# Two-layer graph kernel: x1 transposed by DMA transfers of its 16 bit halves in place of TensorE, with another head and tail

### Which function is being tuned?

```python
# x, adj: (64, 128, 128) float32; every batch element is independent
A_hat = adj + I;  d = (rowsum(A_hat) + 1e-6) ** -0.5
x1 = layernorm(x + relu((d * A_hat * d) @ x @ W.T + b))            # layer 0

hi = x1 @ W1[:128];  hj = x1 @ W1[128:]                             # needs x1 transposed
h  = relu(hi[:, i, None, :] + hj[:, None, j, :] + b1)               # (64, 128, 128, 128)
y  = layernorm(h @ W2 + b2) * gamma + beta
out = layernorm(x1 + einsum('bij,bijh->bih', adj, y))
```

### Which lines change?

In iterations that prepare elements 2 to 64, the transpose of x1 leaves TensorE. GpSimd copies x1 into two planes of 16 bit (the low and the high halves of each float), behind its variance of the first half; SyncE issues one transposing DMA transfer per plane, SBUF to SBUF; ScalarE interleaves the two transposed planes into `x1t` at p = 10, as a copy of 16 bit words. GpSimd's copy of x1 into `nodes` comes right behind the split, ahead of two of its sums. The first element is still transposed on TensorE.

In the head, each first transfer has a semaphore of its own, so that a step waits for its own data; x1's parts of element 1 go partly from GpSimd to VectorE, and the filler matmuls (`warm`) read `z` and are placed otherwise. In the tail, the statistics and weights of the last half of element 64 are done in two quarters (the first on GpSimd, the second on VectorE), the last two pairs are moved out of PSUM by single groups, part of element 63's end comes later, and 16 filler matmuls go.

```diff
@@ sync
+            def transpose_x1(s):
+                before = s - 1 if isinstance(s, int) else sy.snap(sy.to_reg(s - 1))
+                sy.wait_ge(filled, N_FILLED)
+                sy.wait_ge(x1_split, before)
+
+                sy.wait_ge(x1t_moved, before)
+                for k in range(2):
+                    sy.dma_start(halves_t[:, k, :], halves[:, k, :], transpose=True).then_inc(halves_in, 16)
...
             with sy.Fori(1, BATCH - SLOTS + 1) as s:
                 at = slot(sy, s)
+                transpose_x1(s + 2)
                 store(s, at)
@@ gpsimd
+            def split_x1(s, first):
+                moved = 0 if first else gp.snap(gp.to_reg((s - 2) * 32)) if not isinstance(s, int) else (s - 2) * 32
+                ready = s if isinstance(s, int) else gp.snap(gp.to_reg(s))
+                gp.wait_ge(filled, N_FILLED)
+                gp.wait_ge(x1_ready, ready)
+                if not first:
+
+                    gp.wait_ge(halves_in, moved)
+                gp.tensor_copy(halves[:, :, :], x1s[:, :].bitcast(u16).rearrange("n (f k) -> n k f", k=2)).then_inc(x1_split, 1)
...
                 raw_variance(s, 0)
                 variance(s, 0)
+                if not last:
+                    split_x1(s + 1, first)
+                    keep_x1(s + 1, ahead)
                 add_uv(s, 5, first)
-                if not last:
-                    keep_x1(s + 1, ahead)
                 add_uv(s, 6, first)
...
@@ vector, tail
-            ve.wait_ge(a_moved, BATCH * PAIRS)
-            for part in range(4):
-                take_stats(PAIRS - 1, part)
-
-            k, n0 = half_no(BATCH, 1), HALFN
+            for half in range(2):
+                ve.wait_ge(a_moved, BATCH * PAIRS + 1 + half)
+                take_stats(PAIRS - 1, 2 * half)
+                take_stats(PAIRS - 1, 2 * half + 1)
+
+            k, n0, m0 = half_no(BATCH, 1) + 1, HALFN + LASTN, LASTN
@@ scalar
+            def join_x1t(s):
+                ac.wait_ge(halves_in, (s - 1) * 32)
+                ac.activation(x1t[:, :].bitcast(u16).rearrange("f (n k) -> f k n", k=2), halves_t[:, :, :], ACT.Copy).then_inc(x1t_moved, 1)
...
                     if p == 10 and not last:
-                        move_x1t(s + 1)
+                        join_x1t(s + 1)
...
-            for dst, src in ((ident[:, :], ident_in), (w0t[:, :], w0_t),
-                             (b0r[:, :], b0.unsqueeze(0).broadcast_to([N, F])),
-                             (w1a[:, :], w1[0:F, :]), (w1b[:, :], w1[F:2 * F, :]), (b1c[:, :], b1.unsqueeze(1))):
-                ac.dma_start(dst, src).then_inc(consts_l0, 16)
+            ac.dma_start(adjt[:, 1, :], adj_t[0, :, :]).then_inc(adjt_first, 16)
+            ac.dma_start(ident[:, :], ident_in).then_inc(ident_in_place, 16)
+            ac.dma_start(w0t[:, :], w0_t).then_inc(w0t_in, 16)
+            for dst, src in ((w1a[:, :], w1[0:F, :]), (w1b[:, :], w1[F:2 * F, :]), (b1c[:, :], b1.unsqueeze(1))):
+                ac.dma_start(dst, src).then_inc(w1_in, 16)
@@ tensor
-                    if p == PE_TRANSPOSE and not last:
-                        transpose_x1(s + 1)
...
-            pe.wait_ge(a_moved, BATCH * PAIRS - 2)
-            for step in range(1, STEPS // 2):
-                contract(BATCH, step)
-            warm(16, TURN[PAIRS - 3])
-            for step in range(STEPS // 2, STEPS):
+            for step in range(1, STEPS - 1):
                 contract(BATCH, step)
             sum_weights(BATCH)
+            contract(BATCH, STEPS - 1)
```

More of the change, by code:

```diff
@@ L7, in gnn_two_layer_kernel @@
     fp32 = mybir.dt.float32
+    u16 = mybir.dt.uint16
     ALU = mybir.AluOpType
@@ L54, in gnn_two_layer_kernel, with sb @@
     with ctx:
-        def sb(name, shape):
-            return ctx.enter_context(nc.sbuf_tensor(name, shape, fp32))
+        def sb(name, shape, dtype=fp32):
+            return ctx.enter_context(nc.sbuf_tensor(name, shape, dtype))
         def pb(name, shape):
@@ L106, in gnn_two_layer_kernel @@
         x1t = sb("x1t", [F, N])
+        halves = sb("halves", [N, 2, F], u16)
+        halves_t = sb("halves_t", [F, 2, N], u16)
         uv = sb("uv", [HID, 2, 2, N])
@@ L174, in gnn_two_layer_kernel @@
         x1t_made = sem("x1t_made")
+        x1_split = sem("x1_split")
+        halves_in = sem("halves_in")
         x1t_moved = sem("x1t_moved")
@@ L198, in gnn_two_layer_kernel @@
         ep_done = sem("ep_done")
-        consts_l0 = sem("consts_l0")
+        adjn_first = sem("adjn_first")
+        adjt_first = sem("adjt_first")
+        nodes_first = sem("nodes_first")
+        w0t_in = sem("w0t_in")
+        ident_in_place = sem("ident_in_place")
+        b0r_in = sem("b0r_in")
+        w1_in = sem("w1_in")
+        w2_in = sem("w2_in")
         consts = sem("consts")
@@ L206, in gnn_two_layer_kernel @@
         stored = sem("stored")
-        N_CONST = 5 * 16
-        N_CONST_L0 = 6 * 16
-        N_FILLED = 5
+        N_W1 = 3 * 16
+        N_W2 = 2 * 16
+        N_CONST = 3 * 16
+        N_LOADED = 3 * 16
+        N_FILLED = 4
         block = ctx.enter_context(nc.Block())
@@ L221, in half_no @@
             return (s - 1) * 2 + (half + 1)
+        LAST_PAIRS = HALFP // 2
+        LAST_STEPS = HSTEPS // 2
+        LASTN = HALFN // 2
         def slot(eng, s):
@@ L246, in store @@
                 sy.dma_start(out[ds(s - 1, 1), :, :].rearrange("b n f -> n b f"), adjn[:, ds(at, 1), :]).then_inc(stored, 16)
-            load(1, 1)
-            for dst, src in ((w2raw[:, :], w2), (b2raw[:, :], b2.unsqueeze(0).broadcast_to([N, HID])),
-                             (diag4[:, :], diag4_in),
+            sy.dma_start(adjn[:, 1, :], adj[0, :, :]).then_inc(adjn_first, 16)
+            sy.dma_start(nodes[:, 1, :], x[0, :, :]).then_inc(nodes_first, 16)
+            sy.dma_start(b0r[:, :], b0.unsqueeze(0).broadcast_to([N, F])).then_inc(b0r_in, 16)
+            sy.dma_start(w2raw[:, :], w2).then_inc(w2_in, 16)
+            sy.dma_start(b2raw[:, :], b2.unsqueeze(0).broadcast_to([N, HID])).then_inc(w2_in, 16)
+            load(2, 2)
+            for dst, src in ((diag4[:, :], diag4_in),
                              (gammar[:, :], gamma.unsqueeze(0).broadcast_to([N, HID])),
@@ L253, in _ @@
                 sy.dma_start(dst, src).then_inc(consts, 16)
-            for b in range(2, SLOTS + 1):
-                sy.wait_ge(loaded, (b - 1) * 48)
+            for b in range(3, SLOTS + 1):
+                sy.wait_ge(loaded, (b - 2) * N_LOADED)
                 load(b, b % SLOTS)
+            transpose_x1(2)
             with sy.Fori(1, BATCH - SLOTS + 1) as s:
                 at = slot(sy, s)
+                transpose_x1(s + 2)
                 store(s, at)
                 sy.wait_ge(stored, s * 16)
-                sy.wait_ge(loaded, (s + (SLOTS - 1)) * 48)
+                sy.wait_ge(loaded, (s + (SLOTS - 2)) * N_LOADED)
                 load(s + SLOTS, at)
             for s in range(BATCH - SLOTS + 1, BATCH + 1):
+                if s + 2 <= BATCH:
+                    transpose_x1(s + 2)
                 store(s, s % SLOTS)
@@ L300, in raw_variance @@
+            def raw_variance(s, half, count=HALFN):
+                wait_apart(gp, a_stat, (s - 1) * PAIRS + half * HALFP + HALFP * count // HALFN)
                 n0 = half * HALFN
-                gp.tensor_scalar(sq[:, :], st[:, n0:n0 + HALFN, 1], b2len[:, 2:3], sums[:, 3:4], ALU.mult, ALU.add).then_inc(sq_ready, 1)
+                gp.tensor_scalar(sq[:, 0:count], st[:, n0:n0 + count, 1], b2len[:, 2:3], sums[:, 3:4], ALU.mult, ALU.add).then_inc(sq_ready, 1)
                 wait_apart(gp, sq_ready, half_no(s, half))
-                gp.tensor_tensor(var_raw[:, :], sq[:, :], st[:, n0:n0 + HALFN, 2], ALU.add).then_inc(raw_ready, 1)
@@ L305, in variance @@
-            def variance(s, half):
+                gp.tensor_tensor(var_raw[:, 0:count], sq[:, 0:count], st[:, n0:n0 + count, 2], ALU.add).then_inc(raw_ready, 1)
+            def variance(s, half, count=HALFN):
                 wait_apart(gp, raw_ready, half_no(s, half))
-                gp.tensor_scalar(var[:, :], var_raw[:, :], 1.0 / HID, EPS, ALU.mult, ALU.max).then_inc(var_ready, 1)
-            def newton(s, half):
+                gp.tensor_scalar(var[:, 0:count], var_raw[:, 0:count], 1.0 / HID, EPS, ALU.mult, ALU.max).then_inc(var_ready, 1)
@@ L310, in newton @@
+            def newton(s, half, count=HALFN):
                 k = half_no(s, half)
                 gp.wait_ge(y0_ready, k)
-                gp.tensor_tensor(nw[:, 0, :], y0[:, :], var[:, :], ALU.mult).then_inc(nw_q, 1)
+                gp.tensor_tensor(nw[:, 0, 0:count], y0[:, 0:count], var[:, 0:count], ALU.mult).then_inc(nw_q, 1)
                 gp.wait_ge(nw_q, k)
-                gp.tensor_tensor(nw[:, 1, :], nw[:, 0, :], y0[:, :], ALU.mult).then_inc(nw_r, 1)
+                gp.tensor_tensor(nw[:, 1, 0:count], nw[:, 0, 0:count], y0[:, 0:count], ALU.mult).then_inc(nw_r, 1)
@@ L315, in newton, with weights @@
```

(172 more changed lines are left out.)

26 lines of the change are left out of this document (2 added, 24 removed).

### What does the profiler show before the change?

How to read it: one execution, slowest core, us unless ns; L and a number is a source line. 1 busy time by engine, 2 the same in 40 slices (tenths; PEclk the granted TensorE clock), 3 DMA queues, 4 the chain that set the end, 5 groups by cost and what they waited for, 6 DMA issues and landing times.

```text
span 2334.3 us, 172541 instructions
## 1 busy us (share of the span) xinstructions
PE 2315.4 (99%) x72758; PEld 2095.7 (90%) x72758; DVE 2290.1 (98%) x8664; ACT 2173.1 (93%) x4490; POOL 1425.8 (61%) x2684
## 2 busy tenths in 40 slices
PE   7999999999999999999999999999999999999998
PEld 7899899998998999999999999999999999999997
DVE  7999999999999999999999999999999999999998
ACT  7999999999999999999999999999999999999996
POOL 4665665666656656666566665665666656656664
PEclk9999999999999999999999999999999999999999
DMA  1000000000000000000000000000000000000000
GB/s 27 9 13 9 13 13 8 13 9 13 13 8 13 13 9 13 9 13 13 8 13 12 9 13 8 13 13 9 13 11 11 13 9 13 13 8 13 10 9 7
DMA packets 39030, 26.86 MB, mean 12 GB/s; under 512 B 4528, under 2 KB 38448, under 8 KB 38448
## 3 DMA queue, kind: packets, MB, share of 16 engines
q1 hardware_dynamic: 37584, 17.06, 2.7%
q10 hardware_dynamic: 864, 0.33, 0.1%
HBM read 13.18 MB, written 4.19 MB: 7 GB/s over the span
## 4 chain that ended last, share of the span: by engine, by line
PE 98%; ACT 1%; DVE 0%; DMA 0%; ACTq 0%; issue 0%; POOL 0%; POOLq 0%; DVEq 0%
PE ring L812 76%; PE contr L829 19%; PE misc L797 3%; ACT a L691 0%; ACT h L682 0%; PE misc L838 0%; DMA b1c<-in_b 0%; PE ring L803 0%; ACTq L767 0%; ACT h L674 0%; ACT h L668 0%; DVE acc L498 0%; ACT uv L696 0%; POOLq L54 0%; POOL ahat_t L284 0%
## 5 line engine op out<-in xcount | busy, mean ns | idle before, releaser
L812 PEld LDWEIGHTS ring<-w2m,h 128*32 128x32 f32 x65536 | 1888.8, 110 | 187.3 <-issue 184.3
L812 PE MATMUL ring<-w2m,h 128*32 128x128 f32 x65536 | 1929.0, 273 | 1.0 <-ACT a L691 0.8
L458 DVE BATCH_NORM_STATS2 st<-a 128x6 f32<-128x256 f32 x4096 | 1447.4, 410 | 18.0 <-ACT a L691 17.8
L691 ACT ACTIVATE a<-ring 128x1024 f32<-128x1024 f32 x1024 | 1209.1, 1181 | 130.9 <-PE ring L812 128.6
L353 POOL TENSOR_TENSOR uplusv<-uv 128x512 f32<-128x512 f32 x637 | 665.0, 1044 | 548.5 <-DVE h L450 547.8
L450 DVE TENSOR_SCALAR h<-uv 128x128 f32<-128x128 f32 x3456 | 813.6, 287 | 1.4 <-ACT uv L699 1.4
L829 PE MATMUL contr<-a,z 128*32 128x512 f32 x4096 | 577.5, 592 | 0.0
L682 ACT ACTIVATE h<-uv 128x128 f32<-128x128 f32 x1548 | 497.1, 415 | 0.1
L674 ACT ACTIVATE h<-uplusv 128x512 f32<-128x512 f32 x637 | 410.8, 645 | 0.3 <-POOL uplusv L353 0.3
L668 ACT ACTIVATE h<-uv 128x128 f32<-128x128 f32 x640 | 263.3, 411 | 0.0
L829 PEld LDWEIGHTS contr<-a,z 128*32 128x32 f32 x4096 | 168.5, 110 | 3.1 <-issue 3.0
(11 more groups left out here) (83 smaller groups left out, 1113.7 us busy)
## 6 DMA issues: line engine op xcount, KB each, us to landing
adjn<-in_adj SPq DMA_DIRECT2D x64, 64.0 KB, 1.8
nodes<-in_x SPq DMA_DIRECT2D x64, 64.0 KB, 2.0
adjt<-in_adj_t SPq DMA_DIRECT2D x64, 64.0 KB, 2.7
out<-adjn SPq DMA_DIRECT2D x64, 64.0 KB, 1.6
ident<-in_ident ACTq DMA_DIRECT2D x1, 64.0 KB, 2.3
w0t<-in_w_t ACTq DMA_DIRECT2D x1, 64.0 KB, 2.2
b0r<-in_b ACTq DMA_DIRECT2D x1, 64.0 KB, 3.1
w2raw<-in_w SPq DMA_DIRECT2D x1, 64.0 KB, 2.9
```

The lines of the kernel that those rows point to most:

```text
L458: last = ve.bn_stats(st[:, n0:n0 + 2, :].rearrange("p e c -> p (e c)"), a[:, g, 2 * b * HID:2 * (b + 1) * HID])
L691: ac.activation(a[:, 2 * p:2 * p + 2, :].rearrange("p g x -> p (g x)").rearrange("p (c w e) -> p c e w", c=4, e=2), ring[:, r:r + 2, :].re ...
L812: last = pe.matmul(ring[c:c + 32, 2 * TURN[p] + half, HID * e:HID * (e + 1)], h[:, p % HRING, half * UNITS + e, c:c + 32], w2m[:, :], star ...
```

### What were the times without the change?

| | before |
|---|---|
| median of 3 runs | 2335.67 us (2335.43 to 2337.13) |
| profiled execution | 2336.14 us, span 2334.3 us |
| TensorE (PE) busy | 2315.4 us, 99% |
| VectorE (DVE) busy | 2290.1 us, 98% |
| ScalarE (ACT) busy | 2173.1 us, 93% |
| GpSimd (POOL) busy | 1425.8 us, 61% |
| granted TensorE clock, mean | 0.999 of full speed |
| first product starts | 18.00 us |
| last contraction (second half) starts | 2323.65 us |

### What did the forecast say?

The prediction took TensorE to set the pace, about 35.8 us per batch element. It summed 2335.7 us before, plus 57 for the loop, less 7.5 for head and tail, to 2385 us, range 2315 to 2470.

### Faster or slower?

New time over old: 1.1035, so slower.

The changed kernel takes 2579.39 us (2573.71 to 2580.01, 4 runs) against 2335.97 us for the kernel before in the same job (2335.43 to 2337.13). The ratio is 1.1035, with a 95% interval of 1.102 to 1.1051. The prediction had forecast slower, at 2385 us with 2470 us as its upper bound: it fell short by 194 us.

A forecast was written before the change was run, and what follows sets the result against it.

The forecast's parts named there:

- the ring: Loop: ScalarE, waiting for the transfers at x1t, delays its work for the ring, where it has 2 us idle per iteration.
- The size of the wait: Loop, ScalarE before x1t: 2.8 to 4 us, with transfers in at 1229.6 us at the earliest, 1230.5 estimated.
- ScalarE's idle 2 us per iteration: Loop: ScalarE's 2 us idle per iteration was set against its wait for the transfers.
- another 1 us: Loop: perhaps 1 us won back, because VectorE and so GpSimd come earlier once others wait.
- the iteration of before that the prediction read: Trace before: ScalarE moves x1t at 1226.78 us; GpSimd is done with the variance at 1227.02.
- these credits: Loop: ScalarE's 2 us idle and perhaps 1 us from VectorE and GpSimd coming earlier, set against the wait.
- The sum itself: Loop: 0 to 1.5 us more per iteration, likeliest 0.9, plus 57 us over 63 iterations.
- Four matmuls saved in 63 iterations: Loop, TensorE: x1's transpose, 8 instructions at 29 ns, saves 0.24 us an iteration, 15 us in all.
- Head 4 us, tail 3.5 us: Head loses the wait for the last constant, about 4 us; tail's quarters replace a stretch with filler matmuls, about 3.5 us.
- The row that the head's 4 us were hung on: Head: GpSimd idle until 7.19 us, read as the wait for the last constant, about 4 us.
- The strongest way to the other side: Loop: transfers land within some 2 us of the split, ScalarE's idle absorbs the wait, matmuls count in full: 2314 us.

### Why was the prediction wrong?

**The main cause.** The change put x1t on a path that closes the loop, a chain of waits that leads from one iteration into the next, and made it too long. From x1 the way goes over GpSimd's 16 bit split, two transposing transfers, ScalarE's copy at p = 10, ScalarE's move of the next product, and VectorE's statistics. These hold up the rest of VectorE's program, the next x1 in it, and GpSimd's variance with the split behind it. In the kernel before VectorE is busy for all but 0.28 us of an iteration, so nearly each wait that reaches it is lost. With every instruction and transfer kept and only ScalarE's wait for them taken away, the kernel took 2315.2 us for 2579.4: 264 us, all the loss and more, is that one wait. Across five kernels the idle time of VectorE in front of its statistics accounts for 94% of the difference or more (differences are against the kernel with the new head and tail alone):

| kernel | time, us | difference | VectorE idle before its statistics, us | difference |
|---|---|---|---|---|
| new head and tail, x1 transposed on TensorE | 2328.3 | | 18.3 | |
| the changed kernel | 2579.4 | +251.1 | 258.6 | +240.3 |
| its transfers without the transpose | 2498.6 | +170.3 | 178.4 | +160.1 |
| its split 3.4 us earlier in GpSimd's program | 2385.0 | +56.7 | 72.3 | +54.0 |
| nobody waits for its transfers | 2315.2 | -13.1 | 5.2 | -13.1 |

The rest, 10.8 us in the changed kernel, is VectorE being busy for longer (2301.7 us for 2290.9).

The traces also show the loop's own sum, as means over the iterations. From the end of x1 to the start of ScalarE's copy it takes 8.05 us in the changed kernel, 6.76 with plain transfers and 4.93 with the split earlier. From there to the end of the next x1 it takes 31.9 us in all three. Together that is one iteration: 39.9, 38.7 and 36.8 us. Where nobody waits for the transfers an iteration takes 35.7 us, so only some 3.8 us of such a path are free. The way over TensorE took 3.3 us in the kernel before. The new one takes 4.2 us more than is free, and 2.9 and 1.1 us in the other two; by their times, the three kernels lose 4.19, 2.91 and 1.11 us an iteration against the one in which nobody waits.

Point by point:

- **That ScalarE would stand in front of work for the ring, and the kernel be slower: right** in mechanism and direction. ScalarE waited 323.4 us for the transfers.
- **The size of the wait, 2.8 to 4 us and 3.7 at the estimate: too small.** It was 5.13 us a time. The second transfer was to be issued 0.45 us after the first; with transposing ones it was 1.15 us (median), as the first occupies SyncE for so long. The data was to be there some 3.0 us after the split's end; it took 3.6 to 5.4 us, 4.13 on average. Without the transpose it took a median of 2.5. The split was to begin 0.24 us after ScalarE stood there; it began 0.61 us after, on average.
- **That ScalarE's idle 2 us per iteration would take up half of it, and VectorE and GpSimd, coming earlier, another 1 us: this step failed,** and it is the larger part of the miss. It took the slack from the engine that waits, and not from the engine that closes the loop. Of 5.13 us waited, 264.2 / 63 = 4.19 us were lost, so 0.94 us were taken up where 3 were counted on. And nothing came earlier: GpSimd's variance, after which the split comes, ended 0.24 us after ScalarE had reached x1t in the iteration of before that the prediction read, and the split of the changed kernel begins 0.61 us after ScalarE gets there. Outside the wait for its statistics VectorE has next to no pause (275.8 us idle in all, 258.6 of them there), so it can't catch up. Predicted was a net loss of 0.9 us an iteration, measured were 3.99, the matmuls saved already taken off. Of the 3.1 us between them the size of the wait makes 1.4 and these credits 2.1; the matmuls and the slip in the prediction's sum, 0.2 us each, go the other way.
- **The sum itself does not follow from its terms.** A wait of 2.8 to 4 us, less 2 and less 1, is -0.2 to 1.0 us and 0.7 at the estimate, not 0 to 1.5 and 0.9. And the 15 us for the matmuls have no term of their own in the 2385 us.
- **Four matmuls saved in 63 iterations, 15 us at 29 ns an instruction, with VectorE's free time allowing nearly all: right.** With the wait gone they were worth 13.1 us. VectorE's idle time before its statistics was down to 5.2 us in all then, and TensorE held 98% of the chain of waits.
- **Head 4 us, tail 3.5 us: right in size.** Alone they gave 8.1 us. The first product starts at 13.29 us for 18.00; from the last product to the end it is 4.2 us less. The row that the head's 4 us were hung on shows only 1.41 us of waiting for the last constant, and no run took head or tail apart, so what in them brings the time is not shown.
- **The strongest way to the other side**, transfers within 2 us of the split and 2314 us, named the right price: 2315.2 us was measured where nobody waits. Its condition did not hold, not even with plain transfers, whose data was there 2.5 us after the split at the earliest.

The granted clock of TensorE fell from 1.00 to a mean of 0.97. It falls to its lower level, 1.2 GHz or half, for short stretches around the projection of x1t, for which TensorE stands 2.66 us a time; one of them (the columns are those of the windows: the engines' busy times, then the clock as 0.50):

```profile
1201.90:1205.30 3.40, 3.40 (x49) 2.27 (x44) 2.40 (x9) 3.40 (x8) 0.29 (x1) 0.50 0.00 0
```

It cost nothing visible: the 31.9 us from ScalarE's copy to the next x1 are the same at a mean clock of 0.97, of 0.99 (plain transfers) and of 1.00 (the split earlier).

The Trainium skill ("DMA: Bandwidth & Descriptors", section "Constraints" under "DMA Transpose (X-bar)") says that the plain DMA transpose takes 2-byte types only, on the path where the transpose is done by microcode. No run here tries a wider type. The change splits its 32 bit data ahead of the transpose and joins it behind: two transfers, a GpSimd copy of 0.40 us, and a ScalarE copy of 0.49 us where a move of 0.29 us was. The Trainium skill, on the same page under "Rules for kernel authors", says to issue a DMA early and wait on its semaphore late, so that the fixed setup cost overlaps. The runs agree: the same transfers issued 3.4 us earlier after x1 took back 194 us, and waited for by nobody they cost nothing.

### What carries over to other kernels?

When work moves from a compute engine to DMA, price the latency from the last producer to the first instruction of the engine that waits, issue times included, and compare it with what the loop leaves free between them: here 8.05 us against some 3.8. The matmuls saved were 13 us, the latency cost 264 us. Take the slack from the engine that closes the loop and is nearly full (0.28 us here), not from the one that does the waiting (2 us here, of little use). If such a transfer is used at all, its producer goes to the front of its engine's order and its consumer as far back as the program allows.

### What did the runs show of the hardware?

- A transposing transfer of a 128x128 plane of 16 bit, SBUF to SBUF, occupies the issuing queue for 1.09 to 2.34 us (median 1.22) in the changed kernel and lands 2.3 to 4.2 us after its issue (median 2.4). Two in a row, the second 1.15 us behind the first (median), let ScalarE go on 3.6 us after the split's end at best. The plain copy of the same 32 KB takes 0.47 to 1.59 us to issue (median 0.56) and lands in 1.7 to 3.9 us (median 1.9).
- The landing of the same transfers differed by kernel: a median of 2.4 us in the changed kernel, 2.6 us with the split earlier, 3.1 us where nobody waits for them. What they meet there wasn't tried, and stays open. With the split earlier the data came 0.28 us later after the split than in the changed kernel, on average, of 0.90 us an iteration that this kernel still loses against x1 transposed on TensorE.
- A copy of 128x256 words of 16 bit takes 0.49 us on ScalarE and 0.40 us on GpSimd, where copies of the same 64 KB as 128x128 floats took 0.27 us on ScalarE, out of PSUM, and 0.29 us on GpSimd (medians).
